# Where SyncE issues weight loads: between a head step's stores and its loads back

## The chip, the cores and the metric

The kernel runs on one core of a Trainium2 chip. The metric is the time of one execution on the device in microseconds (us), as the median of several runs. The core has five engines that work at once, each from its own queue of instructions, tied together by semaphores: PE (TensorE, matrix products), DVE (VectorE), ACT (ScalarE), POOL (GpSimd) and SP (SyncE). SyncE computes nothing here; it issues the DMAs that move data between the chip's on-chip memory and DRAM, and each of its waits holds back all that it would issue behind it.

## The reference

Two layers over an input x of 2 x 512 rows of 256 columns, each step added to x:

```
x = x + L0_attn(layernorm(x))     # 3 heads over 512 rows, softmax, mean of the heads, output weights
x = x + L0_ffn(layernorm(x))      # ternary weights, silu(up) * gate, down
x = x + L1_attn(layernorm(x))     # 16 heads of 128 columns, causal, the part the change is in
x = x + L1_ffn(layernorm(x))      # int8 rounding of rows and weights, one product, scales, bias
```

For the 16 heads the reference has

```
q, k, v = x @ W_Q[h] + b_Q[h], x @ W_K[h] + b_K[h], x @ W_V[h] + b_V[h]
attn = softmax(where(causal, q @ k.T / sqrt(128), -1e5))
out += (attn @ v) @ W_O[h]
```

## The kernel before

**Tiling.** Products are made in three passes of a high and a low part each (hi*hi, hi*lo, lo*hi), so most tensors exist twice: XT_hi and XT_lo, W_hi and W_lo, PT_hi and PT_lo. The high part is a cast, the low part is what the cast lost.

**Head windows.** Layer 1's attention is a loop over 32 windows w: 16 heads by 2 halves of the input. What each engine does in a window is written out by hand as a list of steps (`PE_ORDER`, `ACT_ORDER`, `DVE_ORDER`). PE makes the scores (S), the projections of later windows (Q, K, V), the product of probabilities and values (`attend`, letters A, B and D) and the output product (O).

**Turning the probabilities by DMA.** PE needs each window's probabilities transposed. For windows 1 to 25 (`FIRST_MOVED` to `LAST_MOVED`) it is done outside PE. ACT writes exponentials into PR, POOL normalises them (`normalise`, L1347 to L1356), DVE transposes 32 x 32 blocks into BT (`turn_blocks`, L1767), and SyncE puts the blocks into their places by a way through DRAM: two stores BT to `turned_dram` (L521), a wait until they have landed (`stored`), and four loads back into MV (L527). ACT casts MV to PT_hi (`moved_hi`, L1152) in the next window, POOL takes the low parts PT_lo (`moved_low`, L1363; in windows 1 and 2 DVE takes some of them), and PE's `attend` uses both (its low pass is L834). POOL works strictly in order: low parts of window w-1 first, then the normalising of window w+1.

**SyncE's head loop.** One pass of the loop at L516 is called step w here. It issues the stores and the loads of head window w, and then the weights.

**Weights of the heads.** Heads come in 8 pairs. A pair's weights come in four parts of 256 KB (Q, K, V and the output weights), loaded by `load_part` (L492) into four places of one tile, `stage`. DVE and ACT cast them from there (`load_a`, L1660 to L1664; `load_b`, L1673), POOL takes low parts (`split_a`, L1319; `split_b`, L1325). A place of `stage` can be loaded again when its users are done, which SyncE waits for on `wa_dve`, `wa_pool` and `wb_pool`. Within the loop a step loads two parts, one or none: steps 1 and 2 load two, later every fourth step (6, 10, ... 22) loads two, two of the others one, and one none. All of SyncE's DMAs go on one queue, spread over 16 DMA engines.

Of the kernel before, what the change touches and what calls it, by code (L numbers as in the profile page):

```python
# [27 lines left out]
CT = SEQ // P  # L28
# [9 lines left out]
QUAD = P // CT  # L38
V_GROUPS = 3
MOVED = 10  # L40
STORES = 16 * 2
LOADS = 16 * CT
# [20 lines left out]
def build(nc, x, wq0, wk0, wv0, fcT, fcb, wupT, wgateT, wdownT, pack1, bias_all, bo1, qw, qb, out):  # L63
    ctx = ExitStack()
    with ctx:
        def sb(name, shape, dt=F32, where=ctx):
            return where.enter_context(nc.sbuf_tensor(name, shape, dt))
# [5 lines left out]
        def sem(name):  # L73
            return ctx.enter_context(nc.semaphore(name))
# [75 lines left out]
        BT = [sb(f"BT{i}", [P, CT, MOVED, QUAD], F32, memb) for i in range(2)]  # L150
        MV = [sb(f"MV{i}", [P, CT, MOVED, QUAD], F32, memb) for i in range(2)]
# [45 lines left out]
        turned_dram = nc.dram_tensor("turned_dram", (2, P, CT, MOVED, QUAD), F32, kind="Internal").ap()  # L197
# [42 lines left out]
        s_low, bt_done = sem("s_low"), sem("bt_done")  # L240
        stored = [sem(f"stored{i}") for i in range(2)]
        moved = [sem(f"moved{i}") for i in range(2)]
        mv_hi, mv_lo = sem("mv_hi"), sem("mv_lo")
# [20 lines left out]
        FIRST_MOVED, LAST_MOVED = 1, WINDOWS - 7  # L264
# [57 lines left out]
        def loads_v(w):  # L322

            return w % 2 == 0 and w // 2 + 1 in FIRST_GROUP[1:]

        def loads_k(w):

            return w % 2 == 1 and (w + 3) // 2 in FIRST_GROUP[1:]

        def loads_o(w):  # L330

            if w == WINDOWS - 6:
                return PAIRS - 1
            return PAIR_OF[(w + 1) // 2] if w % 2 == 1 and (w + 1) // 2 in FIRST_GROUP[1:PAIRS - 1] else 0
# [45 lines left out]
        def moved_windows(w):  # L380

            return max(0, min(w, LAST_MOVED + 1) - FIRST_MOVED)
# [87 lines left out]
        @block.sync  # L470
        def _(sp):
            for h in range(H0):
                sp.dma_start(Wk_sb[:, KD * h:KD * (h + 1), :],
                             wk0[h].rearrange("(k p) e -> p k e", p=P)).then_inc(ld_qk0[h], 16)
            sp.dma_start(X[:, 0:CT, :], x[0].rearrange("(c p) d -> p c d", p=P)).then_inc(ld_x[0], 16)
            for h in range(H0):
                sp.dma_start(Wv_sb[:, KD * h:KD * (h + 1), :],
                             wv0[h].rearrange("(k p) e -> p k e", p=P)).then_inc(ld_v0[h], 16)
            sp.dma_start(X[:, CT:TILES, :], x[1].rearrange("(c p) d -> p c d", p=P)).then_inc(ld_x[1], 16)
            for dst, row in ((fcb_bc, fcb), (bo_bc, bo1), (qb_bc, qb)):  # L480
                sp.dma_start(dst[:], row.rearrange("(a d) -> a d", a=1).to_broadcast([P, D])).then_inc(ld_bias, 16)
            sp.dma_start(qw_sb[:], qw.rearrange("(k p) d -> p k d", p=P)).then_inc(ld_qw, 16)
            for i, w in enumerate((wupT, wgateT)):
                sp.dma_start(wraw[:, i, :].rearrange("p (k e) -> p k e", k=KD),
                             w.rearrange("(k p) e -> p k e", p=P)).then_inc(ld_w[i], 16)
            sp.dma_start(wraw[:, 2, :].rearrange("p (k d) -> p k d", k=ECH),
                         wdownT.rearrange("(k p) d -> p k d", p=P)).then_inc(ld_w[2], 16)

            def load_part(p, part):

                cols = slice(part * W_COLS, (part + 1) * W_COLS)
                sp.dma_start(stage[:, cols], pack1[p][:, cols]).then_inc(ld_pack[part], 16)  # L492

            for part in range(4):
                load_part(0, part)
            sp.dma_start(bias1[:].rearrange("p a b -> p (a b)"), bias_all[:, :]).then_inc(ld_bias1, 16)

            def move_rows(k):

                sp.wait_ge(ln_turned, CT * k)  # L500
                sp.dma_start(ln_dram[:, :, :, :], LNB).then_inc(ln_stored, 16)
                sp.wait_ge(ln_stored, 16 * k)
                for j in range(CT):
                    sp.dma_start(LNM[j * QUAD:(j + 1) * QUAD],
                                 ln_dram.rearrange("(i r) j b x -> j r i b x", i=CT)[j]).then_inc(ln_moved, 16)

            move_rows(1)
            move_rows(2)
            move_rows(3)
            sp.wait_ge(wa_dve, 1)  # L510
            load_part(1, 0)
            sp.wait_ge(wa_pool, 2)
            load_part(1, 1)
            load_part(1, 2)
            move_rows(4)
            for w in range(FIRST_MOVED, LAST_MOVED + 1):  # L516
                if w >= FIRST_MOVED + 2:
                    sp.wait_ge(moved[w % 2], LOADS * ((w - FIRST_MOVED) // 2))
                for blocks, turned in ((slice(0, 6), 3), (slice(6, MOVED), 4)):
                    sp.wait_ge(bt_done, CT * moved_windows(w) + turned)  # L520
                    sp.dma_start(turned_dram[w % 2][:, :, blocks, :],  # L521
                                 BT[w % 2][:, :, blocks, :]).then_inc(stored[w % 2], 16)
                sp.wait_ge(stored[w % 2], STORES * ((w - FIRST_MOVED) // 2 + 1))
                if w >= FIRST_MOVED + 2:
                    sp.wait_ge(mv_lo, CT * moved_windows(w - 1))
                for j in range(CT):
                    sp.dma_start(MV[w % 2][j * QUAD:(j + 1) * QUAD],  # L527
                                 turned_dram[w % 2].rearrange("(i r) j b c -> j r i b c", i=CT)[j]
                                 ).then_inc(moved[w % 2], 16)
                q = PAIR_OF[(w + 3) // 2] if loads_k(w) else PAIRS  # L530
                if q < PAIRS - 1:
                    sp.wait_ge(wa_dve, q + 1)
                    load_part(q + 1, 0)
                q = PAIR_OF[w // 2 + 1] if loads_v(w) else PAIRS
                if q < PAIRS - 1:
                    sp.wait_ge(wa_pool, 2 * q + 2)
                    load_part(q + 1, 1)
                    load_part(q + 1, 2)
                q = loads_o(w - 1) if w > FIRST_MOVED + 1 else 0
                if w == FIRST_MOVED or 0 < q < PAIRS - 1:  # L540
                    sp.wait_ge(wb_pool, q + 1)
                    load_part(q + 1, 3)


            stores = (((y_added, 1), (y_done, 1)), ((y_done, 3), ), ((y_added, 3), ), ((y_done, 4), ))
            for i, ready in enumerate(stores):
                t0, t1 = 2 * i, 2 * i + 2
                for signal, count in ready:
                    sp.wait_ge(signal, count)
                rows = slice(t0 % CT * P, (t0 % CT + t1 - t0) * P)  # L550
                sp.dma_start(out[t0 // CT, rows, :].rearrange("(c p) d -> p c d", p=P),
                             OUT[:, t0:t1, :]).then_inc(st_out, 16)
            sp.wait_ge(st_out, 16 * len(stores))
# [1444 lines left out]
```

## Time and profile before

| | before |
|---|---|
| median of 3 runs | 493.93 us (493.33 to 494.09) |
| the profiled execution | 493.55 us, its span 491.8 us |
| PE busy | 477.9 us, 97% of the span |
| DVE, ACT, POOL busy | 377.2, 302.4, 276.6 us |
| DMA packets of SyncE's queue | 37.4% of 16 DMA engines' span |

The span goes from the first to the last instruction of the program; 1.75 us of the profiled execution lie around it. The rows and sums below come from this one execution. Idle time of an engine that nobody waits for costs nothing, so the rows are read from PE's waits backwards.

### The profile page before, as it was taken

What the parts mean: (1) busy time and instruction counts of PE and PEld (TensorE: products, weight loads), DVE (VectorE), ACT (ScalarE), POOL (GpSimd) and SP (SyncE); (2) the same over time, 40 slices, a digit from 0 to 9 for tenths busy, and PEclk for the clock granted to TensorE, in tenths of its full rate; (3) what the DMA queues carried; (4) which work ended last, traced back from release to release, by engine and by line L of the source; (5) the groups of instructions that cost most, each with busy time, mean ns of one, the idle gap of its engine ahead of it and who ended that gap; (6) DMA issues with size and microseconds to landing.
All of it is one profiled execution on the core that took longest, in us unless ns stands there. A gap on an engine that the chain in (4) does not pass through costs nothing.

```text
span 491.8 us, 8887 instructions
## 1 busy us (share of the span) xinstructions
PE 477.9 (97%) x3000; PEld 429.4 (87%) x3000; DVE 377.2 (77%) x971; ACT 302.4 (62%) x706; POOL 276.6 (56%) x369
## 2 busy tenths in 40 slices
PE   8999999999999999999999999999999999999993
PEld 7888988899888888888999999999999999899982
DVE  2775767785885498988878878878878896667896
ACT  2386436436645667765766766766776776655664
POOL 1344324313656556468786786786786797421363
PEclk9999999999999999999999999999999999999999
DMA  9912000020222003766755656756647646000002
GB/s 285 370 42 87 1 0 1 0 87 1 73 80 75 12 0 100 216 182 169 205 142 169 203 143 169 202 141 170 200 133 184 193 126 175 1 1 1 1 1 85
DMA packets 55629, 54.47 MB, mean 111 GB/s; under 512 B 3745, under 2 KB 50465, under 8 KB 55585
## 3 DMA queue, kind: packets, MB, share of 16 engines
q1 hardware_dynamic: 54496, 52.86, 37.4%
q10 hardware_dynamic: 1088, 1.05, 0.6%
q8 instruction: 24, 0.39, 0.4%
q14 instruction: 21, 0.16, 0.1%
HBM read 34.37 MB, written 19.53 MB: 110 GB/s over the span
## 4 chain that ended last, share of the span: by engine, by line
PE 81%; DVE 7%; ACT 4%; DMA 3%; issue 2%; POOL 1%; SPq 1%; ACTq 0%; DVEq 0%; POOLq 0%
PE bank L458 12%; PE bank L459 12%; PE bank L867 5%; PE bank L760 5%; PE bank L452 4%; PE bank L834 4%; PE bank L454 4%; PE bank L453 4%; PE bank L795 3%; PE bank L796 3%; PE bank L797 3%; PE bank L874 3%; PE bank L666 2%; PE bank L668 2%; PE bank L672 2%; PE bank L642 2%
## 5 line engine op out<-in xcount | busy, mean ns | idle before, releaser
L1141 ACT ACTIVATE PR<-SM,nmax 128x128 f32<-128x128 f32 (+3 forms) x128 | 72.1, 563 | 59.4 <-DVE nmax L1748 58.5
L1363 POOL TENSOR_TENSOR PT_lo<-MV,PT_hi 128x512 fp32r<-128x512 f32 (+1 forms) x96 | 84.8, 918 | 40.7 <-ACT PT_hi L1152 40.7
L1748 DVE CUSTOM_DVE_ANT_0 SM<-bank,causal 128x384 f32<-128x384 f32 (+3 forms) x102 | 54.2, 531 | 15.2 <-PE bank L797 12.6
L1307 POOL TENSOR_TENSOR E_lo<-E,E_hi 128x512 fp32r<-128x512 f32 x24 | 31.1, 1296 | 57.7 <-ACT E_hi L1051 57.3
L458 PE MATMUL bank<-XT_hi,W_hi 128*128 128x512 f32 x128 | 52.3, 409 | 1.0 <-ACT XT_hi L1015 0.9
L1767 DVE STREAM_TRANSPOSE BT<-PR 128x128 f32<-128x128 f32 (+1 forms) x100 | 48.2, 499 | 5.3 <-POOL PR L1347 3.3
L459 PE MATMUL bank<-XT_hi,W_lo 128*128 128x512 f32 x128 | 50.3, 393 | 0.0
L1152 ACT CAST PT_hi<-MV 128x512 fp32r<-128x512 f32 (+1 forms) x100 | 40.1, 451 | 0.8 <-DMA MV<-turned_dram 0.8
L760 PE MATMUL bank<-XT_lo,W_hi 128*128 128x512 f32 x128 | 39.8, 392 | 0.0
L1165 ACT ACTIVATE Z_hi<-bank,bias 128x512 fp32r<-128x512 f32 x31 | 21.4, 689 | 29.2 <-PE bank L834 29.1
L458 PE MATMUL bank<-PT_hi,V_hi 128*128 128x128 f32 (+3 forms) x130 | 38.5, 308 | 0.0
L1046 ACT ACTIVATE E<-bank,nmax 128x512 f32<-128x512 f32 x24 | 16.5, 688 | 35.4 <-DVE nmax L1530 35.3
L452 PE MATMUL bank<-W_hi,XT_hi 128*128 128x256 f32 x128 | 36.1, 282 | 1.1 <-DVE Q_lo L1733 1.1
L459 PE MATMUL bank<-PT_hi,V_lo 128*128 128x128 f32 (+3 forms) x130 | 36.6, 319 | 0.0
L454 PE MATMUL bank<-W_hi,XT_lo 128*128 128x256 f32 x128 | 35.9, 280 | 0.0
L453 PE MATMUL bank<-W_lo,XT_hi 128*128 128x256 f32 x128 | 35.8, 280 | 0.0
L795 PE MATMUL bank<-K_parts,Q_hi 128*128 128x384 f32 (+3 forms) x102 | 35.0, 343 | 0.0
L1334 POOL TENSOR_TENSOR HID_lo<-HID,HID_hi 128x512 fp32r<-128x512 f32 x16 | 21.4, 1337 | 23.0 <-ACT HID_hi L1096 22.9
L796 PE MATMUL bank<-K_parts,Q_hi 128*128 128x384 f32 (+3 forms) x102 | 34.1, 335 | 0.0
L797 PE MATMUL bank<-K_parts,Q_lo 128*128 128x384 f32 (+3 forms) x102 | 34.0, 334 | 0.0
L1350 POOL TENSOR_SCALAR PR<-PR,rec 128x256 f32<-128x256 f32 x64 | 33.9, 543 | 0.0
L1347 POOL TENSOR_TENSOR PR<-PR,rec 128x128 f32<-128x128 f32 x32 | 14.2, 443 | 29.5 <-DVE rec L1755 29.5
(210 smaller groups left out, 1538.1 us busy)
## 6 DMA issues: line engine op xcount, KB each, us to landing
MV<-turned_dram SPq DMA_DIRECT2D x100, 160.0 KB, 3.3
turned_dram<-BT SPq DMA_DIRECT2D x25, 384.0 KB, 2.9
stage<-pack SPq DMA_DIRECT2D x32, 256.0 KB, 4.2
turned_dram<-BT SPq DMA_DIRECT2D x25, 256.0 KB, 2.7
ln_dram<-Wq_sb SPq DMA_DIRECT2D x4, 512.0 KB, 2.6
Wk_sb<-ln_dram SPq DMA_DIRECT2D x16, 128.0 KB, 2.9
X<-x SPq DMA_DIRECT2D x2, 512.0 KB, 8.6
wraw<-wupT SPq DMA_DIRECT2D x1, 1024.0 KB, 10.0
```

The lines of the kernel that those rows point to most:

```text
L452: pe.matmul(dst, a_hi, b_hi, start=first, stop=False, skip_group_check=share)
L453: pe.matmul(dst, a_hi, b_lo, start=False, stop=False, skip_group_check=share)
L454: return pe.matmul(dst, a_lo, b_hi, start=False, stop=last, skip_group_check=share)
L458: pe.matmul(dst, a_hi, b_hi, start=first, stop=False, skip_group_check=share)
L459: return pe.matmul(dst, a_lo, b_hi, start=False, stop=False, skip_group_check=share)
L760: mm = pe.matmul(bank[(3 * w + which) % 2][:], W_hi[p % 2][:, which, k, cols], XT_lo[:, k, half_cols(b)], start=False, stop=(k == KD - 1))
L795: pe.matmul(dst[:, 0:n], Q_hi[:, slot, cols], K_hi[:, slot, 0:n], start=True, stop=False)
L796: pe.matmul(dst[:, 0:n], Q_hi[:, slot, cols], K_lo[:, slot, 0:n], start=False, stop=False)
L797: pe.matmul(dst[:, 0:n], Q_lo[:, slot, cols], K_hi[:, slot, 0:n], start=False, stop=True).then_inc(s_psum, 1)
L1141: act.activation(PR[:, c, 0:(c + 1) * P], SM[:, c % 2, 0:(c + 1) * P], ACT.Exp, bias=nmax1[:, c:c + 1], scale=-1.0, accum_out=sum1[:, c:c ...
L1363: pool.tensor_tensor(by_quad(PT_lo[w % 2], c), moved_part(w, c), by_quad(PT_hi[w % 2], c), ALU.subtract).then_inc(mv_lo, 1)
L1748: dve.tensor_tensor_reduce(SM[:, c % 2, 0:n], s_bank(w, c)[:, 0:n], mask, 1.0, HIGHEST, ALU.add, ALU.min, nmax1[:, c:c + 1]).then_inc(s_ma ...
```

## The change

The block that issues a step's weight parts becomes a function. Step w now calls it for step w-1, behind its own two stores and ahead of the wait for them. Behind the last step it is called once more, where it issues nothing.

```diff
-            for w in range(FIRST_MOVED, LAST_MOVED + 1):
...
-                q = PAIR_OF[(w + 3) // 2] if loads_k(w) else PAIRS
+            def load_weights_behind(w):
+                q = PAIR_OF[(w + 3) // 2] if loads_k(w) else PAIRS
                 if q < PAIRS - 1:
                     sp.wait_ge(wa_dve, q + 1)
                     load_part(q + 1, 0)
...
                 if w == FIRST_MOVED or 0 < q < PAIRS - 1:
                     sp.wait_ge(wb_pool, q + 1)
                     load_part(q + 1, 3)
+
+            for w in range(FIRST_MOVED, LAST_MOVED + 1):
+                if w >= FIRST_MOVED + 2:
+                    sp.wait_ge(moved[w % 2], LOADS * ((w - FIRST_MOVED) // 2))
+                for blocks, turned in ((slice(0, 6), 3), (slice(6, MOVED), 4)):
+                    sp.wait_ge(bt_done, CT * moved_windows(w) + turned)
+                    sp.dma_start(turned_dram[w % 2][:, :, blocks, :],
+                                 BT[w % 2][:, :, blocks, :]).then_inc(stored[w % 2], 16)
+                if w > FIRST_MOVED:
+                    load_weights_behind(w - 1)
+                sp.wait_ge(stored[w % 2], STORES * ((w - FIRST_MOVED) // 2 + 1))
+                if w >= FIRST_MOVED + 2:
+                    sp.wait_ge(mv_lo, CT * moved_windows(w - 1))
+                for j in range(CT):
+                    sp.dma_start(MV[w % 2][j * QUAD:(j + 1) * QUAD],
+                                 turned_dram[w % 2].rearrange("(i r) j b c -> j r i b c", i=CT)[j]
+                                 ).then_inc(moved[w % 2], 16)
+            load_weights_behind(LAST_MOVED)
```

SyncE's queue before, from the weights of step 1 (the first two rows) over step 2 with its two stores, four loads and two weight parts:

```order
L492 DMA stage<-pack 128x512 [waits wa_dve]
L492 DMA stage<-pack 128x512 [waits wb_pool]
L521 DMA turned_dram<-BT 512x1x192 [waits bt_done]
L521 DMA turned_dram<-BT 512x1x128 [waits bt_done]
L527 DMA MV<-turned_dram 32x4x320 [waits stored0]
L527 DMA MV<-turned_dram 32x4x320 x3
L492 DMA stage<-pack 128x512 [waits wa_pool]
L492 DMA stage<-pack 128x512
```

The same stretch of SyncE's queue in the changed kernel, from the stores of step 2 to the loads of step 3 (the stores are L537 there, the loads L545):

```order
L537 DMA turned_dram<-BT 512x1x192 [waits bt_done]
L537 DMA turned_dram<-BT 512x1x128 [waits bt_done]
L492 DMA stage<-pack 128x512 [waits wa_dve]
L492 DMA stage<-pack 128x512 [waits wb_pool]
L545 DMA MV<-turned_dram 32x4x320 [waits stored0]
L545 DMA MV<-turned_dram 32x4x320 x3
L537 DMA turned_dram<-BT 512x1x192 [waits bt_done,moved1]
L537 DMA turned_dram<-BT 512x1x128 [waits bt_done]
L492 DMA stage<-pack 128x512 [waits wa_pool]
L492 DMA stage<-pack 128x512
```

Step 1's two parts moved from ahead of step 2's stores to behind them, and now stand ahead of step 2's loads; step 2's own parts moved behind the stores of step 3.

The second place is the last step with two parts, step 22 (pair 7's), and step 23. SyncE's queue before:

```order
L527 DMA MV<-turned_dram 32x4x320 [waits mv_lo,stored0]
L527 DMA MV<-turned_dram 32x4x320 x3
L492 DMA stage<-pack 128x512 [waits wa_pool]
L492 DMA stage<-pack 128x512
L521 DMA turned_dram<-BT 512x1x192 [waits bt_done,moved1]
L521 DMA turned_dram<-BT 512x1x128 [waits bt_done]
```

And in the changed kernel:

```order
L545 DMA MV<-turned_dram 32x4x320 [waits mv_lo,stored0]
L545 DMA MV<-turned_dram 32x4x320 x3
L537 DMA turned_dram<-BT 512x1x192 [waits bt_done,moved1]
L537 DMA turned_dram<-BT 512x1x128 [waits bt_done]
L492 DMA stage<-pack 128x512 [waits wa_pool]
L492 DMA stage<-pack 128x512
```

The two parts of pair 7 moved behind step 23's stores.

## Rows read from the trace of the kernel before

**Rows 1.** The page, part 1: engine, busy us (share of the span), instructions.

```profile
PE 477.9 (97%) x3000; PEld 429.4 (87%) x3000; DVE 377.2 (77%) x971; ACT 302.4 (62%) x706; POOL 276.6 (56%) x369
```

**Rows 2.** All waits of PE, 203 to 410 us: us, times, longest.

```profile
PE bank L834 <- POOL PT_lo L1363: 1.0, 1, 1.0
```

**Rows 3.** One stretch: us, then PE, PEld, DVE, ACT, POOL busy, clock, DMA share, GB/s.

```profile
258.54:267.81 9.27, 9.27 (x61) 8.51 (x60) 8.17 (x23) 6.10 (x17) 5.44 (x7) 1.00 0.59 172
```

**Rows 4.** Timeline, POOL's low parts in a middle window: start us, us, what.

```profile
262.37 3.59 POOL L1363 TENSOR_TENSOR PT_lo<-MV,PT_hi 128x512 fp32r<-128x512 f32 x4 [2.20 <-ACT PT_hi L1152]
```

**Rows 5.** The chain that ended last: PE's low pass of that window.

```profile
268.94 0.63 PE bank L834 x4
```

**Rows 6.** Timeline, ACT's first cast of step 10's loads.

```profile
280.61 1.04 ACT L1152 CAST PT_hi<-MV 128x512 fp32r<-128x512 f32 x2 [0.28 <-DMA MV<-turned_dram]
```

**Rows 7.** Timeline, PE at its one wait.

```profile
222.13 0.86 PE L834 MATMUL bank<-PT_lo,V_hi 128*128 128x512 f32 x4 [1.03 <-POOL PT_lo L1363]
```

**Rows 8.** Timeline, POOL in windows 3 and 4.

```profile
208.62 2.46 POOL L1363 TENSOR_TENSOR PT_lo<-MV,PT_hi 128x512 fp32r<-128x512 f32 x2 [4.21 <-ACT PT_hi L1152]
211.04 0.45 POOL L1347 TENSOR_TENSOR PR<-PR,rec 128x128 f32<-128x128 f32 x1
...
218.72 3.36 POOL L1363 TENSOR_TENSOR PT_lo<-MV,PT_hi 128x512 fp32r<-128x512 f32 x4 [3.93 <-ACT PT_hi L1152]
```

**Rows 9.** Timeline, DVE's turn of blocks in window 3.

```profile
211.52 0.90 DVE L1767 STREAM_TRANSPOSE BT<-PR 128x128 f32<-128x128 f32 x2 [0.29 <-POOL PR L1347]
```

**Rows 10.** DVE busy from there on (columns: us, DVE, clock, DMA share, GB/s).

```profile
211.52:217.40 5.88, 5.70 (x17) 1.00 0.74 194
```

**Rows 11.** Timeline, ACT's casts of the loads of steps 2 and 3.

```profile
207.92 1.54 ACT L1152 CAST PT_hi<-MV 128x512 fp32r<-128x512 f32 x4 [0.51 <-DMA MV<-turned_dram]
...
217.42 0.62 ACT L1141 ACTIVATE PR<-SM,nmax 128x384 f32<-128x384 f32 x1 [0.53 <-DVE nmax L1748]
218.04 1.53 ACT L1152 CAST PT_hi<-MV 128x512 fp32r<-128x512 f32 x4
```

**Rows 12.** Timeline, SyncE's issues, steps 1 to 3 (us are issue time).

```profile
193.34 1.73 SPq L527 DMA_DIRECT2D MV<-turned_dram  x4
195.12 0.90 SPq L492 DMA_DIRECT2D stage<-pack  x2
198.22 2.25 SPq L521 DMA_DIRECT2D turned_dram<-BT  x2
202.54 1.76 SPq L527 DMA_DIRECT2D MV<-turned_dram  x4
...
211.99 1.76 SPq L527 DMA_DIRECT2D MV<-turned_dram  x4
```

**Rows 13.** From issue to landing, the four loads of step 2.

```profile
DMA to landing us min/median/max: 2.7/3.3/4.0
```

**Rows 14.** From issue to landing, the four loads of step 3.

```profile
DMA to landing us min/median/max: 2.7/3.3/3.6
```

**Rows 15.** From issue to landing, one weight part at 138.57, alone.

```profile
DMA to landing us min/median/max: 3.2/3.2/3.2
```

**Rows 16.** From issue to landing, the two weight parts of step 1.

```profile
DMA to landing us min/median/max: 3.8/3.9/4.0
```

**Rows 17.** From issue to landing, the two weight parts of step 2.

```profile
DMA to landing us min/median/max: 4.7/4.8/4.9
```

**Rows 18.** The stretch between step 2's stores and loads, columns as in rows 3.

```profile
202.55:203.45 0.90, 0.90 (x5) 0.73 (x4) 0.88 (x5) 0.03 (x1) 0.90 (x3) 1.00 0.00 0
```

**Rows 19.** Timeline, DVE's casts of moved weight parts (pairs 1 and 7).

```profile
208.12 0.42 DVE L1673 CAST WO_hi<-stage 128x512 fp32r<-128x512 f32 x1
...
396.25 0.41 DVE L1664 CAST W_hi<-stage 128x512 fp32r<-128x512 f32 x1
```

**Rows 20.** Timeline, SyncE's issues, steps 22 and 23.

```profile
387.34 0.90 SPq L492 DMA_DIRECT2D stage<-pack  x2
389.50 2.75 SPq L521 DMA_DIRECT2D turned_dram<-BT  x2
```

More of the change, by code:

```diff
@@ L515, in _ @@
             move_rows(4)
-            for w in range(FIRST_MOVED, LAST_MOVED + 1):
[L517 to L529, printed above, removed]
+            def load_weights_behind(w):
                 q = PAIR_OF[(w + 3) // 2] if loads_k(w) else PAIRS
```

## Prediction

> **What bounds the kernel now.** I read the page first, then PE's waits over the head windows, then single windows of the middle, then SyncE's timeline and the engines around the one place where PE waits. On the page PE is busy for 97% of the span [rows 1]. The diff touches nothing before step 1 of SyncE's head loop and nothing behind step 25, so the question is what PE does from 203 to 410 us. There PE waited once, for 1.0 us [rows 2]. A window of the middle, cut out at 9.27 us, has PE busy for all of it [rows 3]. Such windows can't get shorter by moving DMAs, only longer, if the loads back come so late that PE runs dry. How late that is: GpSimd's low parts end at 262.37 + 3.59 = 265.96 [rows 4], and PE takes them up at 268.94 [rows 5], so this chain has about 3.0 us to spare. A shorter cover is tried by the trace itself: at step 10 ACT's first cast waited 0.28 us for the loads [rows 6], and PE's only wait is still the one of [rows 2].
>
> **The one place where the loads reach PE.** It is at 222.13, a wait of 1.03 us for GpSimd's low parts of head window 3 [rows 7]. I follow it back. Those start at 218.72 [rows 8], behind ACT's casts of 218.04, which stand in ACT's order behind an exponential [rows 11] that needs a maximum from DVE. DVE is busy from 211.52 to 217.40 but for 0.18 us [rows 10], and at 211.52 it had waited 0.29 us for GpSimd's normalised rows [rows 9]. These (211.04) stand in GpSimd's order right behind the low parts of head window 2, which began at 208.62 [rows 8]. Those need ACT's casts of 207.92, and these waited 0.51 us for the loads back of step 2 [rows 11]. So from the landing of step 2's loads, near 207.9, to PE's wait the links are tight. A shift d of that landing moves the end by d, down to a floor: ACT was ready at 207.92 - 0.51 = 207.41, so a gain there ends at 0.51 us. The loads of step 3 don't bind. The last is issued near 213.3 [rows 12] and lands 3.6 us behind [rows 14], so near 216.9, and ACT comes to its casts at 218.04 for reasons of its own.
>
> **The change part by part.** As many weight parts are issued, with the same waits. Only the place differs: one step later, and ahead of the loads instead of behind them.
>
> *SyncE's own time.* Two parts cost 0.90 us of issue [rows 12]. At step 2 the stores end issuing at 198.22 + 2.25 = 200.47, and the loads go out at 202.54, when the stores have landed [rows 12]. The issues would end at 201.4, inside a wait that is there anyway: cost nothing. Without that wait they would cost the 0.90. The semaphores that the parts wait for were met at the old place at once (step 1's parts went out at 195.12, right behind loads that end at 193.34 + 1.73 = 195.07 [rows 12]); at a later place they are met all the more.
>
> *What comes off the loads.* At step 2, with two parts behind them, the slowest of the four loads landed 4.0 us behind its issue [rows 13]; at step 3, with none behind, 3.6 [rows 14]. I take 0.4 us earlier.
>
> *What is put ahead of the loads.* Alone on the queue a part landed 3.2 us behind its issue [rows 15]. Two parts issued 0.47 us apart landed 3.8 and 4.0 us behind their own issues [rows 16], the second 0.47 + 0.2, so some 0.65 us, behind the first. At step 2 they would land near 200.5 + 3.2 = 203.7, and at 204.3. The queue has room for them: from 202.55 to 203.45, between stores and loads, the DMA engines stood still [rows 18]. Most of the parts' 1.3 us of transfer falls there. The rest pushes the loads by an amount that no row shows: from nothing (the hole takes all) to 0.8 us (the loads' first byte waits from 203.45 until the second part has landed at 204.3). I take 0.1, near the lower end, since the parts are issued some 2 us before the loads [rows 12] and a landing comes behind the last byte. Where one part moves (3.2 us alone) nothing is left over.
>
> *The stores.* Those of step 3 stood behind step 2's loads and two parts, and had landed only at 211.99 [rows 12], when the next loads follow. They come sooner without the parts ahead. That buys nothing, as step 3 doesn't bind.
>
> *The users of the weights.* Every part comes some 5 us later. Pair 1's output weights, near 204.3, are cast by DVE at 208.12 [rows 19]. The tightest are two parts of pair 7, issued at 387.34 before; they would go out behind step 23's stores, at 389.50 + 2.75 = 392.25 [rows 20], and the first would land at 395.5. DVE casts it at 396.25 [rows 19]: 0.8 us of cover. With step 1's landings, up to 4.0 us [rows 16], it is just in time; with step 2's 4.9 us [rows 17], where the queue was full, it is 0.9 us late.
>
> *Sum.* 493.55 (the profiled execution) - 0.4 (nothing behind step 2's loads) + 0.1 (what is left of the parts ahead) = 493.25, all else hidden. The median of the runs lies 0.38 above that execution: **493.6 us**.
>
> **A rule that speaks against it.** The rows have two parts of one queue landing one behind the other, and step 2's parts, issued behind its loads, 4.7 us and more behind their issue [rows 16, 17]. The Trainium skill, "DMA: Bandwidth & Descriptors", section "Queues, rings and completion order", says that each DMA engine takes the descriptors of a ring in order, and that a completion's semaphore write lands only behind every earlier write of that engine. By this rule the loads' completion will stand behind all of the weights' bytes, where it stood ahead of them. The order of these landings agrees with it. What that would do as a mechanism of this kernel is rival two.
>
> **The rivals.** *One: step 2's loads come a little later, not earlier.* The stores' completion suffers from weights behind it as the loads' did (0.4 us), or the hole is too small. A d of 0.1 to 0.8, in the middle 0.4, gives 494.3. For it: no row shows stores with weights right behind them. Against it: the hole [rows 18].
>
> *Two, slower: the loads wait out all of the weights.* If the parts only begin when the loads would have begun, step 2's landing goes back by their whole 1.3 us, PE's wait of 222.13 becomes 2.3 us and the time 495.2. It decides by over 0.2% from a shift of 1.0 us on. In the other windows the 3.0 us of cover takes it. Against it: the parts leave SyncE 2 us ahead of the loads.
>
> *Three, slower: pair 7's parts are late.* DVE stands for 0.9 us at 396.25; passed on in full that is 494.8. Against it: a queue as full as step 2's is needed, and PE has cover.
>
> *Four, faster: PE's wait of 222.13 goes altogether*, 1.03 us, 492.9. Against it: the floor of 0.51 us.
>
> **How the numbers follow.** The forecast has 0.60, rival one 0.24, two 0.09, three 0.02, four 0.05. A measurement of this kernel can't tell about 0.2%, 1.0 us, from no change. The forecast and rival one lie within it, two and four beyond it, and three is on its edge and counts half to either side. So faster 0.05, same 0.85, slower 0.10. The range goes from 493.0 (the full 0.51 us and 0.4 for the spread of the runs) to 494.8 (the push of 0.8 us).
>
> **What would show it.** After: the weights between stores and loads; the last load of step 2 landing at 207.4 to 207.8; a wait under 0.5 us at ACT's first cast of head window 2; PE's wait near 222 at 0.5 to 0.9 us; middle windows at 9.27 us; no wait at DVE's cast for pair 7. I am wrong if PE has new waits in the middle windows, if that one wait grows past 2 us, or if step 2's loads land behind 208.7.

## The result, and the profile after

The changed kernel took 495.3 us (median of 13 runs, 494.04 to 497.49) against 493.37 us for the kernel before (13 runs, 492.48 to 494.09): a ratio of 1.0038, with an interval of 1.0027 to 1.005. That is 1.9 us, or 0.4%, slower, above the forecast's range. The profiled execution took 494.99 us with a span of 493.2, 1.4 us more than before. The page's busy times hardly differ from [rows 1], so the new time is waiting:

```profile
PE 478.1 (97%) x3000; PEld 429.1 (87%) x3000; DVE 377.5 (77%) x971; ACT 302.2 (61%) x706; POOL 276.7 (56%) x369
```

The view that shows it is that of PE's waits from 203 to 410 us, where [rows 2] had one line (us, times, longest):

```profile
PE bank L458 <- ACT PT_hi L1158: 1.1, 1, 1.1
PE bank L840 <- POOL PT_lo L1369: 1.0, 1, 1.0
PE bank L458 <- DVE V_lo L1736: 0.3, 1, 0.3
PE bank L840 <- DVE PT_lo L1779: 0.2, 1, 0.2
```

The old wait for GpSimd is still there and still 1.0 us. Three are new. PE's timeline says where they and the old one stand:

```profile
210.66 0.50 PE L458 MATMUL bank<-PT_hi,V_hi 128*128 128x512 f32 x1 [1.07 <-ACT PT_hi L1158]
...
212.39 0.80 PE L840 MATMUL bank<-PT_lo,V_hi 128*128 128x512 f32 x3 [0.25 <-DVE PT_lo L1779]
...
223.25 0.85 PE L840 MATMUL bank<-PT_lo,V_hi 128*128 128x512 f32 x4 [1.04 <-POOL PT_lo L1369]
...
404.81 0.47 PE L458 MATMUL bank<-XT_hi,W_hi 128*128 128x512 f32 x1 [0.27 <-DVE V_lo L1736]
```

The first two are at the attention products of head window 2, the tiles that step 2's loads bring back. ACT's timeline answers to [rows 11]: its casts of those loads begin at 209.07, not 207.92, and the wait ahead of them has grown from 0.51 to 2.18 us. The casts of step 3's loads still wait for no load.

```profile
209.07 1.54 ACT L1158 CAST PT_hi<-MV 128x512 fp32r<-128x512 f32 x4 [2.18 <-DMA MV<-turned_dram]
...
219.15 1.52 ACT L1158 CAST PT_hi<-MV 128x512 fp32r<-128x512 f32 x4
```

SyncE's timeline answers to [rows 12]. L537 are the stores, L492 the weight parts, L545 the loads:

```profile
197.69 2.25 SPq L537 DMA_DIRECT2D turned_dram<-BT  x2
199.98 1.12 SPq L492 DMA_DIRECT2D stage<-pack  x2
202.44 1.75 SPq L545 DMA_DIRECT2D MV<-turned_dram  x4
```

The profiled head happened to come to this place 0.53 us earlier (stores at 197.69, not 198.22), but the loads went out only 0.10 earlier: the gap grew from 4.32 to 4.75 us. Three answers give times from issue to landing in step 2: the second store, the two parts, and the four loads.

```profile
DMA to landing us min/median/max: 3.0/3.0/3.0
...
DMA to landing us min/median/max: 4.8/5.1/5.4
...
DMA to landing us min/median/max: 4.2/4.7/5.3
```

Before, the second store landed in 2.6 us:

```profile
DMA to landing us min/median/max: 2.6/2.6/2.6
```

So the loads are issued 0.43 us later, measured from the stores, and the last then needs 5.3 us where it needed 4.0 [rows 13]; to two decimals the growth is 1.24 us. Together that is 1.67 us, the growth of ACT's wait. Parts issued from 199.98 and landing in 4.8 to 5.4 us are under way until some 206 us, far into the loads. The stretch that held nothing before [rows 18] now holds them, and they move slowly (us, five engines, clock, DMA share, GB/s):

```profile
202.00:204.00 2.00, 2.00 (x13) 1.78 (x12) 1.95 (x10) 1.11 (x4) 1.87 (x4) 1.00 0.81 127
204.50:207.00 2.50, 2.50 (x15) 2.10 (x14) 2.15 (x6) 2.00 (x4) 0.00 (x0) 1.00 1.05 255
```

From 202 to 204 the DMA engines are 0.81 busy for 127 GB/s, half of what they move in the stretch behind it. The trace also has every piece that the DMA engines moved, and its size tells whose it is: 2,048 bytes for a weight part, 1,280 for a load. The pieces of the two parts move from 201.58 to 205.56. The first piece of the loads moves at 204.34, 1.90 us behind their issue; before it was at 203.51, 0.97 behind. So 0.93 of the 1.24 us had passed before the loads' first byte moved.

**From there to the end.** PE's low pass of each window is in the chain of waits. Before (start us, us):

```profile
211.32 0.82 PE bank L834 x4
222.13 0.86 PE bank L834 x4
231.64 0.63 PE bank L834 x4
...
380.22 0.63 PE bank L834 x4
389.50 0.63 PE bank L834 x4
398.77 0.63 PE bank L834 x4
408.04 0.63 PE bank L834 x4
```

After:

```profile
212.39 0.86 PE bank L840 x4
223.25 0.85 PE bank L840 x4
232.76 0.63 PE bank L840 x4
...
381.34 0.63 PE bank L840 x4
390.61 0.63 PE bank L840 x4
409.71 0.63 PE bank L840 x4
```

At 212.39 PE is 1.07 us behind, or 1.6 us if the head's 0.53 is allowed for. From 223.25 to 390.61 the distance stays at 1.1 us: the middle windows cost nothing. From 390.61 to 409.71 are 19.10 us, where two windows took 18.54, so 0.56 is lost again at step 23. There DVE waited for pair 7, where it had not in [rows 19]:

```profile
398.20 0.43 DVE L1670 CAST W_hi<-stage 128x512 fp32r<-128x512 f32 x1 [0.75 <-DMA stage<-pack]
```

The two losses make 2.2 us; the early head takes back 0.5 and the end of the program 0.3, which leaves the 1.4 us of the two spans.

### The profile page after: what moved, and what is told of

Its sections match the earlier page's. It is cut to its first block, busy times and chain, and to the rows that moved or that the text cites. A ratio compares the mean times of both kernels' runs of the same rounds, so it can differ in the third digit from the quotient of the medians.

```text
span 493.2 us, 8887 instructions
## 1 busy us (share of the span) xinstructions
PE 478.1 (97%) x3000; PEld 429.1 (87%) x3000; DVE 377.5 (77%) x971; ACT 302.2 (61%) x706; POOL 276.7 (56%) x369
## 4 chain that ended last, share of the span: by engine, by line
PE 76%; DVE 8%; DMA 6%; ACT 5%; issue 2%; POOL 2%; SPq 1%; ACTq 0%; DVEq 0%; POOLq 0%
PE bank L458 11%; PE bank L459 11%; PE bank L766 5%; PE bank L873 5%; PE bank L452 4%; PE bank L840 4%; PE bank L454 3%; PE bank L453 3%; PE bank L802 3%; PE bank L801 3%; PE bank L803 3%; PE bank L880 2%; PE bank L672 2%; PE bank L674 2%; PE bank L678 2%
```

## The experiments

Five theories stand in the expectations. A: step 1's two parts, ahead of step 2's loads, hold these back. B: the loss is spread over the other steps. C: pair 7's parts come too late for DVE. D: the gap takes one part, and only the second hurts. E: weight bytes near the loads slow them, whatever the order or the queue. Ratios are to the kernel before, run on the same chip beside it.

**Which step costs.** Five kernels move parts of some steps only. They are the changed kernel with a list of the steps whose parts go between stores and loads; the others' go behind their own loads, as before:

```diff
+            between = range(FIRST_MOVED + 1, LAST_MOVED + 1)
...
-                if w > FIRST_MOVED:
+                if w - 1 in between:
                     load_weights_behind(w - 1)
...
-            load_weights_behind(LAST_MOVED)
+                if w not in between:
+                    load_weights_behind(w)
```

The list above is all steps but step 1:

> The changed kernel with step 1's two parts back behind step 1's loads, everything else as changed; so nothing stands ahead of or behind step 2's loads. Theory A (step 1's two parts, ahead of step 2's loads, hold these back; the loss is there): the wait of PE near 210 goes, step 2's slowest load lands 3.3 to 3.7 us behind its issue, PE's wait near 222 is 0.5 to 0.7 us, and the time is that of before to within 0.5 us. Theory B (the loss is spread over the middle windows and the other steps with two parts): the time stays 1.2 us or more above before.

Measured 493.65 us against 493.29, 1.0006 [0.9997, 1.0015]. ACT's wait at step 2 went to 0.2 us, and the new waits at the products of window 2 are gone. The wait for GpSimd near 222 stayed at 1.0 us, where A had expected 0.5 to 0.7. PE's waits:

```profile
PE bank L842 <- POOL PT_lo L1371: 1.0, 1, 1.0
PE bank L458 <- DVE V_lo L1738: 0.2, 1, 0.2
```

The second of these is at step 23. Pair 7's parts are still moved in this kernel; DVE waited for them again, and PE's low passes there are 19.02 us apart (388.84 to 407.86) in place of 18.54:

```profile
396.31 0.43 DVE L1672 CAST W_hi<-stage 128x512 fp32r<-128x512 f32 x1 [0.64 <-DMA stage<-pack]
```

Step 1 alone, `between = (FIRST_MOVED, )`:

> The kernel of before with only step 1's two parts moved behind step 2's stores (step 2's own parts stay behind its loads). Theory A: 1.2 to 2.0 us above before, with PE waits near 210 and 222. Theory B: less than 0.5 us above before.

Measured 495.67 us, 1.0049 [1.0037, 1.0062], 2.4 us and so more than the 1.2 to 2.0 that A gave: this one step alone costs as much as the whole change, within the intervals. PE's waits, and below them the landing of step 2's loads:

```profile
PE bank L458 <- ACT PT_hi L1160: 1.5, 1, 1.5
PE bank L842 <- DVE PT_lo L1781: 0.3, 1, 0.3
...
DMA to landing us min/median/max: 4.8/5.2/5.9
```

Step 22 alone (pair 7), `between = (LAST_MOVED - 3, )`:

> The kernel of before with only step 22's two parts (pair 7) moved behind step 23's stores. Theory C (these parts come too late for DVE's cast and this costs time too): DVE waits 0.5 to 1 us for the part, PE waits 0.2 to 0.5 us near 404, and the time is 0.2 to 0.5 us above before. Theory A: no change beyond 0.2 us.

Measured 493.67 us, 1.0012 [1.0, 1.0024], 0.6 us with an interval that begins at nothing. In its profile pair 7's parts landed in 4.1 to 4.4 us and DVE did not wait for them. The place is on its edge: at the 4.8 us of the changed kernel it waits, at 4.1 it doesn't. Step 23's loads, behind those parts, landed in up to 4.7 us here (3.4 before), and PE's low passes there stayed 18.55 us apart. So loads that late cost nothing at this place; in the two profiles with a loss PE waited for DVE's V_lo, behind the late weights.

The steps with one part alone, `[w for w in range(FIRST_MOVED + 2, LAST_MOVED + 1) if w % 4 != 2]`:

> The kernel of before with only the steps moved that have one part (4, 5, 8, 9, 12, ...). Theories A and C: no change, within 0.2 us of before, PE waits as before. Theory B: 0.5 us or more above before.

Measured 493.2 us, 0.9999 [0.9989, 1.0009]. PE's only wait is the old one.

All but steps 1 and 22, so that the other two-part steps are in, `[w for w in range(FIRST_MOVED + 1, LAST_MOVED + 1) if w != LAST_MOVED - 3]`:

> The changed kernel with step 1's two parts and step 22's two parts back behind their own steps' loads; all else as changed, step 2's parts behind step 3's stores included. Theories A and C together (the loss is in step 1's and in step 22's parts, and nothing in the middle windows): 0.1 to 0.4 us below before, with no PE wait near 211 and near 404. Theory B (some of the loss is in the other steps with two parts): above before.

Measured 493.5 us against 493.39, 1.0000 [0.999, 1.001]. In this profile ACT waited 1.2 us for step 2's loads although step 1's parts were at their old place; the issue of those loads, seen in SyncE's timeline, took 3.21 us in place of 1.76:

```profile
202.64 3.21 SPq L546 DMA_DIRECT2D MV<-turned_dram  x4
```

B falls: the other steps, single or double, cost nothing that can be measured.

**How many parts, and on which side.** One part, pair 2's first, goes ahead of step 2's loads, on the kernel before; its old place in step 1 is left out:

```diff
+                if w == FIRST_MOVED + 1:
+                    sp.wait_ge(wa_dve, 2)
+                    load_part(2, 0)
                 sp.wait_ge(stored[w % 2], STORES * ((w - FIRST_MOVED) // 2 + 1))
...
-                if q < PAIRS - 1:
+                if q < PAIRS - 1 and w > FIRST_MOVED:
```

> The kernel of before with one of step 1's two parts (pair 2's first) moved between step 2's stores and loads; the other stays behind step 1's loads. Theory A (loads stand in the queue behind the reads of the parts ahead of them): the slowest load of step 2 lands 4.3 to 5.0 us behind its issue (before 4.0, with two parts ahead 5.3), ACT waits 0.7 to 1.5 us for it, the time is 0.2 to 1.0 us above before. Theory D (the gap between stores and loads takes one part and only the second is too much): as before within 0.2 us.

Measured 493.83 us against 492.91, 1.0014 [1.0002, 1.0025]. The loads landed in 3.2 to 4.3 us, and ACT waited 1.0 us. But here too the issue of the loads was long, 2.77 us in place of 1.76, which is more than ACT's wait grew, so the profile doesn't say what one part ahead costs PE by itself. The first of the four, which went out ahead of the long one, landed in 3.2 us; in the kernels with no part just ahead of these loads it landed in 2.6 to 2.8. So one part ahead is not free for the loads.

The same part right behind those loads (the same lines, below the four loads):

> The same part in the same step, but right behind step 2's loads, with step 2's own two parts behind it: the same bytes near the loads, in the other order. Theory A (order): loads of step 2 land as before (3.7 to 4.2 us for the slowest), the time is that of before within 0.3 us. Theory E (bytes near the loads slow them, whatever the order): loads and time as with the one part ahead of them.

Measured 493.53 us, 1.001 [0.9999, 1.0021]. Three parts then stand behind the loads, and these landed in 2.6 to 3.5 us; ACT did not wait. The two times are not told apart, so D stays open in time. What is shown is that parts behind the loads hold them back little or not at all: 3.5 us at most here, 3.7 and 3.4 in the two kernels with no part near them (step 1 left alone, and the last experiment). E does not allow for that.

Both parts between the two stores of step 2:

```diff
+                    if w == FIRST_MOVED + 1 and turned == 3:
+                        sp.wait_ge(wa_dve, 2)
+                        load_part(2, 0)
+                        sp.wait_ge(wb_pool, 1)
+                        load_part(1, 3)
...
-                if q < PAIRS - 1:
+                if q < PAIRS - 1 and w > FIRST_MOVED:
...
-                if w == FIRST_MOVED or 0 < q < PAIRS - 1:
+                if w > FIRST_MOVED and 0 < q < PAIRS - 1:
```

> The kernel of before with both of step 1's parts moved to between the two stores of step 2, 1.7 us earlier in the queue than in the change. Theory A: the parts' reads are over when the loads come, so the slowest load lands 3.7 to 4.3 us behind its issue; the second store stands behind the parts instead and lands 0.3 to 1.2 us later than before, so the loads go out that much later; time 0.1 to 1.0 us above before, less than half of the loss that the same two parts cause behind the stores (2.4 us). Theory E: as much loss as there.

Measured 495.87 us, 1.0058 [1.0038, 1.0079]. The expectation missed: the earlier place doesn't recover half of the loss, it loses no less. The loads themselves took about what they took before (2.7 to 4.4 us), but now the second store waited, 4.9 us to its landing, and the loads wait for that store. Its landing, and the loads' issue 2.0 us later than in [rows 12], or 2.5 measured from the first store:

```profile
DMA to landing us min/median/max: 4.9/4.9/4.9
...
204.57 1.75 SPq L532 DMA_DIRECT2D MV<-turned_dram  x4
```

**On another queue.** Pair 2's first two parts are issued by ACT in head window 2, and left out of SyncE's code:

```diff
+                if w == FIRST_MOVED + 1:
+                    for part, done, count in ((0, wa_dve, 2), (1, wa_pool, 4)):
+                        cols = slice(part * W_COLS, (part + 1) * W_COLS)
+                        act.wait_ge(done, count)
+                        act.dma_start(stage[:, cols], pack1[2][:, cols]).then_inc(ld_pack[part], 16)
```

> The kernel of before with two parts (pair 2's first two; the output weights stay behind step 1's loads) issued by ACT on its own DMA queue at the start of head window 2, at about the time of step 2's loads. The same 512 KB move beside these loads as in the change, but not ahead of them in SyncE's queue. Theory A (what counts is to stand behind the parts in one queue): the slowest load of step 2 lands 4.0 to 4.6 us behind its issue, and the time is less than 1 us above before (ACT's two issues, about 1 us, are in it). Theory E (bytes near the loads slow them, whatever the queue): 5 us or more behind its issue, and 1.5 to 3 us above before.

Measured 495.08 us against 493.39, 1.0029 [1.0018, 1.004]. The parts went out at 193.70, 7 us ahead of ACT's cast behind them in the program, and so met step 1's loads (issued from 193.33), not step 2's. Those needed up to 6.0 us, where they had needed 3.6. The second of these loads went out at 193.68, just ahead of the parts, and needed 4.8. ACT's timeline, and the landing of step 1's loads:

```profile
193.70 0.85 ACTq L1268 DMA_DIRECT2D stage<-pack  x2
...
200.67 0.62 ACT L1153 CAST PT_hi<-MV 128x512 fp32r<-128x512 f32 x1 [1.73 <-DMA MV<-turned_dram]
...
DMA to landing us min/median/max: 2.6/5.1/6.0
```

A queue of their own doesn't keep the parts off the loads. The Trainium skill, "DMA: Bandwidth & Descriptors", section "Issuing engines are not separate DMA queues", says that transfers of different issuing engines run on the same 16 DMA engines and interleave; the 6.0 us agree. Since the parts were issued among the four loads and not behind them, this run doesn't separate the queue from the moment of issue.

**The other direction.** The parts that stand behind step 2's loads go behind step 3's:

```diff
-                q = PAIR_OF[w // 2 + 1] if loads_v(w) else PAIRS
+                v = w - 1 if w == FIRST_MOVED + 2 else w
+                q = PAIR_OF[v // 2 + 1] if loads_v(v) and w != FIRST_MOVED + 1 else PAIRS
```

> The kernel of before with step 2's own two parts moved behind step 3's loads, so that nothing stands ahead of or behind step 2's loads. Theory A: the slowest load lands 3.3 to 3.7 us behind its issue, ACT waits under 0.3 us for it, and the time is 0.1 to 0.3 us below before. If it is the prediction's chain that holds (the end moves one to one with that landing): 0.4 to 0.5 us below.

Measured 492.58 us against 492.91, 0.9991 [0.9978, 1.0004]: the lowest median of all, but the interval takes in no change. The loads landed in 2.6 to 3.4 us, and ACT didn't wait. PE's wait for GpSimd didn't move:

```profile
PE bank L835 <- POOL PT_lo L1364: 1.0, 1, 1.0
```

## Why the prediction was wrong, point by point

**What bounds the kernel, the middle windows: right.** They stayed at 9.27 us, in the changed kernel and with the steps taken apart (0.9999 and 1.0000).

**SyncE's own time: right in itself, wrong in its neighbour.** The issue of two parts lies inside the wait for the stores. But that wait grew by 0.43 us, since the second store landed later with weights behind it: in 3.0 us, and in 2.8 with step 1's parts alone or one part, in place of 2.6. Rival one named this and the sum had no term for it.

**What comes off the loads, 0.4 us: wrong.** Parts behind the loads are not what made these 4.0 us: with three behind, they landed in 3.5. Two profiles in which nothing near step 2 was changed show the spread: 3.5 us with the single parts moved, 4.3 with step 22's. The difference of 4.0 and 3.6 that the term rests on is no larger than that.

**What is put ahead of the loads, 0.1 us: the step that failed.** It measured 1.24 us on the loads and 0.43 on the stores. I had landed the parts 3.2 us behind their issue, a row of a part alone [rows 15], and at 0.65 us of spacing; here they took 4.8 to 5.4 us, much as step 2's parts did before [rows 17]. I had also called the still stretch of 0.9 us [rows 18] room for their bytes, and taken two spacings of landings, 1.3 us, for their whole transfer. Their pieces moved for 4.0 us, from 201.58 to 205.56 (step 1's parts at their old place for 2.3, from 196.87 to 199.21), and the loads were out at 202.44. The upper bound of 0.8 us came from the same optimistic landing. What happened is rival two's mechanism, at a chance of 0.09: it priced the push at the parts' whole 1.3 us and the time at 495.2, and against it I held that the parts leave SyncE 2 us ahead. They do, and it doesn't help. That its 495.2 is so near the 495.3 measured is in part luck: it held neither the stores' 0.43 nor what pair 7 costs, and it counted from a median of 493.93, where the kernel before now measured 493.37. The rule that the prediction weighed (the Trainium skill, "DMA: Bandwidth & Descriptors", "Queues, rings and completion order") has each DMA engine take a ring's descriptors in order, and a completion wait behind the earlier writes of its DMA engine. The runs agree with it on both sides: parts ahead, loads at 5.3 to 5.9 us or a store at 4.9; parts behind, loads at 3.5. Order is not all of it: the store just ahead of the parts landed later too.

**The one place where the loads reach PE: the price right, the place wrong.** A late landing does move the end one to one, as I had it. From before to after ACT's casts went from 207.92 to 209.07 and from 218.04 to 219.15, and PE's low pass of window 3 from 222.13 to 223.25: 1.1 us each, or 1.6 to 1.7 with the head's 0.53. My sign that the loads land behind 208.7 was met: ACT's cast began at 209.07. But I had followed step 2's loads to the wait at 222, and that wait stays at 1.0 us whether ACT waits 0, 0.5, 1.0 or 2.2 us for them. They reach PE one window sooner, at its own products of window 2 at 210.66, which had some slack before and now have none. There PE loses what the landing loses, and it comes to 222 as late as what it waits for. Rival two's sign that this wait grows to 2.3 us failed for that reason; the loss came by way of new waits at 210.66 and 212.39. So the size of that wait doesn't tell what the loads cost. The same holds for a gain. With step 1 left alone and in the last experiment ACT's wait of 0.51 us falls to 0.2 or nothing, the wait near 222 is still 1.0 us, and yet PE comes out of it sooner:

```profile
221.48 0.86 PE L842 MATMUL bank<-PT_lo,V_hi 128*128 128x512 f32 x4 [1.04 <-POOL PT_lo L1371]
...
220.53 0.86 PE L835 MATMUL bank<-PT_lo,V_hi 128*128 128x512 f32 x4 [0.98 <-POOL PT_lo L1364]
```

Measured from step 2's first store (197.87 and 197.10 there, 198.22 before), that is 0.3 and 0.5 us sooner than 222.13. With the single parts moved, where step 2 is untouched, it is 0.2 us sooner too, so no gain by the order is shown. Whether all that feeds the wait at 222 hangs on these loads, or on PE's own delay, I have not tested.

**The users of the weights: half right.** Pair 1 and the pairs up to 6 have room. The first of pair 7's parts landed in 4.8 us, and DVE waited 0.75 of the 0.9 us of rival three, at a chance of 0.02. It cost 0.56 us in that profile, and 0.48 in that of the kernel with all steps but step 1. In time, this step alone costs 0.6 us with an interval down to 0. A is shown; C is seen in two profiles, is small, and is not shown in time.

**Open.** Why the parts' bytes move at half the rate from 202 to 204 us; what one part ahead costs by itself; and whether moving parts away from step 2 wins anything.

## What to carry to other kernels

Price a bulk transfer put ahead of an urgent one by landings of its kind under the same load, over its whole flight from issue to landing: a still stretch of the DMA engines between two urgent transfers is not room for it if that flight ends behind the stretch. On one queue, bulk goes behind the urgent loads; ahead of them, or ahead of the store they wait for, it is they who wait, and a store right ahead of it landed 0.3 to 0.4 us later here. And look for the first instruction of the bounding engine that uses the late tile, by its name, before following a chain to a wait that is already there. The length of such a wait says little if the engine comes to it late for the same reason; compare when the engine leaves it.

## What the runs showed of the hardware that I had not expected

After PE had stood for 1.5 us at 211 in the kernel with step 1's parts alone, its granted clock fell to 0.50 (1.2 GHz) from 213 on and came back to 1.00 (2.4 GHz) by 216.7. The stretches (columns as in [rows 3]):

```profile
210.00:213.10 3.10, 1.49 (x8) 1.26 (x8) 1.90 (x2) 2.55 (x7) 2.57 (x3) 1.00 0.71 227
213.30:216.50 3.20, 3.20 (x10) 2.82 (x11) 2.93 (x10) 1.18 (x3) 3.16 (x6) 0.50 0.48 122
216.70:220.00 3.30, 3.30 (x24) 3.12 (x23) 3.02 (x8) 1.95 (x6) 0.00 (x0) 1.00 0.98 267
```

It did the same in the kernel with parts between the stores, where PE had stood 2.3 us, and not in the changed kernel's profile, with 1.07 us. In both kernels the wait near 222 is missing from PE's waits or down to 0.2 us: the half clock used it up, so it cost little.

The issue of four loads by SyncE takes 1.76 us as a rule, and 1 to 1.5 us more in two profiles (2.77 and 3.21 us above), once with one part ahead of the loads and once with none. Why is open.
